# Phi for four tiles at once in split fp32r, products ahead of scores, and thirteen nearly equal column widths in a non-local attention block

## The edit

- Phi and g are projected for four tiles at once, in one period out of four. Phi comes of fp32r halves of the weights and of x, in six matmuls of 512 columns; g stays in plain fp32, four tiles one after the other. ScalarE rounds x and takes phi's high part out of PSUM, GpSimd makes x's low part, VectorE phi's low part.
- In each step the products of tile T-2 now stand ahead of the scores of tile T.
- The 6400 columns are cut into twelve widths of 492 and one of 496; a step's two widths start each at a PSUM bank of its own.
- The low part of the probabilities is written over the scores; SBUF places are given by hand.
- In the head the strips of theta use the product PSUM pairs, the scores of tile 0 follow strip by strip, and two matmuls run on ones before the weights are in. w_theta, w_phi, w_g and w_out are loaded by the SP queue.
- In the last tile the probabilities are rounded in eight pieces, and the spare input blocks are loaded over theta_lo.

The core of the diff (pair_use numbers the uses of the PSUM pairs in the order of walk; the moved loads and the numbering of semaphores are left out):

```diff
...
+    WIDTH = N // (2 * STEPS - 1) // 4 * 4
+    assert BANK >= N - 2 * (STEPS - 1) * WIDTH > 0
     CHUNK_STEPS = ((0,), (1, 2), (3, 4), (5, 6))
     CHUNKS = len(CHUNK_STEPS)
     assert [j for steps in CHUNK_STEPS for j in steps] == list(range(STEPS))
     PROJ_AT = 4
     RECIP_AT = 3
-    USES = STEPS + 1
+    WARM = (512, 384)
+    GROUP = 4
+    GROUPS = B * TILES // GROUP
+    GCOLS = GROUP * P
...
         theta_hi = sb("theta_hi", [CI, N], f32r)
+        theta_lo_at = place[0]
         theta_lo = sb("theta_lo", [CI, N], f32r)
         y_sum = sb("y_sum", [CI, N])
+        scores_at = [place[0] + i * N * 4 for i in range(2)]
         scores = [sb(f"scores{i}", [P, N]) for i in range(2)]
+        probs_lo = [sb(f"probs_lo{i}", [P, N], f32r, over=scores_at[i]) for i in range(2)]
         probs_hi = sb("probs_hi", [P, N], f32r)
-        probs_lo = sb("probs_lo", [P, N], f32r)
         stage = sb("stage", [P, STAGES, KC, HALF])
-        x_tile = [sb(f"x_tile{i}", [P, KC, P]) for i in range(2)]
-        phi_full = sb("phi_full", [CI, P])
-        phi_hi = [sb(f"phi_hi{i}", [CI, P], f32r) for i in range(2)]
-        phi_lo = [sb(f"phi_lo{i}", [CI, P], f32r) for i in range(2)]
-        g_full = [sb(f"g_full{i}", [P, CI]) for i in range(2)]
+        x_group = sb("x_group", [P, KC, GCOLS])
+        x_hi = sb("x_hi", [P, KC, GCOLS], f32r)
+        x_lo = sb("x_lo", [P, KC, GCOLS], f32r)
+        w_phi_hi = sb("w_phi_hi", [P, KC, CI], f32r)
+        w_phi_lo = sb("w_phi_lo", [P, KC, CI], f32r)
+        phi_hi = [sb(f"phi_hi{i}", [CI, GCOLS], f32r) for i in range(2)]
+        phi_lo = [sb(f"phi_lo{i}", [CI, GCOLS], f32r) for i in range(2)]
+        g_full = [sb(f"g_full{i}", [P, GCOLS]) for i in range(2)]
...
+            return j * 2 * WIDTH
         def end(j):
-            return min(N, (j + 1) * PAIR)
+            return min(N, (j + 1) * 2 * WIDTH)
         def step_of(column):
-            return column // PAIR
+            return column // (2 * WIDTH)
+        def banks_of(j):
+            if j == STEPS - 1:
+                return [(start(j), N - start(j))]
+            return [(start(j), WIDTH), (start(j) + WIDTH, WIDTH)]
...
+        VECTOR_PIECE = 1
+        LAST_PIECES = ((0, WIDTH), (WIDTH, 2 * WIDTH)) + tuple((start(j), end(j)) for j in range(1, STEPS))
+        def pieces(U):
+            if U == LAST:
+                return LAST_PIECES
+            return tuple((start(steps[0]), end(steps[-1])) for steps in CHUNK_STEPS)
...
+        def walk(theta, project, score, products, output, close):
+            theta(0, 0)
+            project(0)
+            step = 0
+            for j in range(1, STRIPS):
+                theta(0, j)
+                while strips_before_step(step) <= j:
+                    score(0, step)
+                    step += 1
+            for j in range(step, STEPS):
+                score(0, j)
+            close(0)
+            for T in range(1, LAST + 3):
+                own, _, multiplies = runs(T)
+                if T == TILES:
+                    for i in range(STRIPS):
+                        theta(1, i)
+                for j in range(STEPS):
+                    if j == PROJ_AT and own and T % GROUP == GROUP - 1 and T < LAST:
+                        project((T + 1) // GROUP)
+                    if T == TILES + 2:
+                        for i in OUTPUT_BEFORE.get(j, ()):
+                            output(0, i)
+                    if multiplies:
+                        products(T - 2, j)
+                    if own:
+                        score(T, j)
+                    if T == TILES + 1:
+                        for i in OUTPUT_AFTER.get(j, ()):
+                            output(0, i)
+                    if is_last(T):
+                        for i in range(strips_after(j - 1) if j else 0, strips_after(j)):
+                            output(B - 1, i)
+                close(T)
...
+            def load_group(G):
+                if G:
+                    sp.wait_ge(pair_filled, projection(G - 1) + 1)
+                for i in range(0, GROUP, 2):
+                    b, t = (G * GROUP + i) // TILES, (G * GROUP + i) % TILES
+                    sp.dma_start(x_group[:, :, i * P:(i + 2) * P], xf[b, :, :, t * P:(t + 2) * P]
+                                 ).then_inc(x_group_in, 16)
...
                 for i, (stationary, moving) in enumerate(parts):
-                    for at in range(start(j), end(j), BANK):
-                        width = min(BANK, N - at)
-                        last = nc.tensor.matmul(into[:, at - start(j):at - start(j) + width], stationary[:, :],
+                    for h, (at, width) in enumerate(banks_of(j)):
+                        last = nc.tensor.matmul(into[:, h * BANK:h * BANK + width], stationary[:, :],
                                                 moving[:, at:at + width], start=i == 0, stop=i == len(parts) - 1)
                 return last
-            def project(T, par, into, signal):
-                pe.wait_ge(x_tile_in[par], (T - par) * 8 + 16)
-                for k in range(KC):
-                    nc.tensor.matmul(into[:, 0:P], w_phi[:, k, :], x_tile[par][:, k, :],
-                                     start=k == 0, stop=k == KC - 1)
-                for k in range(KC):
-                    last = nc.tensor.matmul(into[:, BANK:BANK + CI], x_tile[par][:, k, :], w_g[:, k, :],
-                                            start=k == 0, stop=k == KC - 1)
-                last.then_inc(signal, 1)
+            def project(G):
+                into = pair[projection(G) % 2]
+                if G == 0:
+                    pe.wait_ge(w_phi_ready, 1)
+                await_pair(projection(G))
+                pe.wait_ge(x_ready, G + 1)
+                parts = ((w_phi_lo, x_hi), (w_phi_hi, x_lo), (w_phi_hi, x_hi))
+                for i, (stationary, moving) in enumerate(parts):
+                    for k in range(KC):
+                        nc.tensor.matmul(into[:, 0:GCOLS], stationary[:, k, :], moving[:, k, :],
+                                         start=i == 0 and k == 0, stop=i == len(parts) - 1 and k == KC - 1)
+                for t in range(GROUP):
+                    for k in range(KC):
+                        last = nc.tensor.matmul(into[:, BANK + t * CI:BANK + (t + 1) * CI],
+                                                x_group[:, k, t * P:(t + 1) * P], w_g[:, k, :],
+                                                start=k == 0, stop=k == KC - 1)
+                last.then_inc(pair_filled, 1)
...
+            def score(T, j):
+                into, filled, drained, n = scores_of(T, j)
+                if n >= 2:
+                    pe.wait_ge(drained, n - 1)
+                if j == 0 and T % GROUP == 0:
+                    pe.wait_ge(pair_drained, projection(T // GROUP) + 1)
+                if T == 0:
+                    pe.wait_ge(head_drained, strips_before_step(j))
+                if T == TILES:
+                    pe.wait_ge(pair_drained, theta_use((end(j) - 1) // STRIP) + 1)
+                of = T // GROUP % 2
+                tile = slice(T % GROUP * P, T % GROUP * P + P)
+                parts = ((phi_lo[of][:, tile], theta_hi), (phi_hi[of][:, tile], theta_lo), (phi_hi[of][:, tile], theta_hi))
+                product(into, parts, j).then_inc(filled, 1)
+            def products(U, j):
+                par = U % 2
+                if j == 0:
+                    pe.wait_ge(g_ready, U + 1)
+                if U == LAST and j == 0:
+                    pe.wait_ge(tail_lo_ready, 1)
+                if U == LAST or chunk_of(j) is not None:
+                    pe.wait_ge(lo_ready, lo_count(U, j))
+                if U >= 1 or j >= 2:
+                    pe.wait_ge(y_added, U * STEPS + j - 1)
+                else:
+                    pe.wait_ge(head_drained, STRIPS + len(HEAD_SCORES) - 1 + j)
+                parts = ((g_lo[par], probs_hi), (g_hi[par], probs_lo[par]), (g_hi[par], probs_hi))
+                product(y_pair[y_buffer(par, j)], parts, j).then_inc(y_filled, 1)
...
+            pe.wait_ge(warm_ready, 1)
+            for width in WARM:
+                nc.tensor.matmul(y_pair[1][:, 0:width], scores[1][:, 0:P], scores[1][:, 0:width], start=True, stop=True)
+            pe.wait_ge(theta_weights_in, 16)
+            walk(theta, project, score, products, output_strip, close)
...
+            def round_x(G):
+                act.wait_ge(x_group_in, 16 * (GROUP // 2) * (G + 1))
+                nc.scalar.activation(x_hi[:, :, :], x_group[:, :, :], ACT.Copy).then_inc(x_hi_ready, 1)
+            def round_phi(G):
+                act.wait_ge(pair_filled, projection(G) + 1)
+                nc.scalar.activation(phi_hi[G % 2][:, :], pair[projection(G) % 2][:, 0:GCOLS], ACT.Identity,
+                                     bias=bias_phi[:, :]).then_inc(phi_hi_ready, 1)
...
+            round_x(0)
+            theta(0, 0)
+            act.wait_ge(weights_in, 16 * WEIGHTS)
```

(188 more changed lines are left out.)

318 lines of the change are left out of this document (74 added, 244 removed).

## What the kernel has to compute

```
theta = conv1x1(x, theta_w, theta_b)          # b, n, 128   n = 6400
phi   = conv1x1(x, phi_w, phi_b)              # b, 128, m   m = 6400
g     = conv1x1(x, g_w, g_b)                  # b, m, 128
f     = einsum('bnc,bcm->bnm', theta, phi)
p     = softmax(f, axis=1)                    # over n, for each m
y     = einsum('bnm,bmc->bnc', p, g)
out   = conv1x1(y, W_w, W_b) + x
```

## The kernel as it stood

| what | before |
|---|---|
| time, median of 3 runs | 1914.59 us (1914.17 to 1914.73) |
| the profiled execution's own time | 1913.66 us |
| its span in the trace | 1911.9 us |
| TensorE (PE) busy | 1896.1 us, 99% of the span |
| VectorE (DVE) busy | 1654.8 us, 87% |
| GpSimd (POOL) busy | 1537.1 us, 80% |
| ScalarE (ACT) busy | 1291.8 us, 68% |
| TensorE busy from 0 to 60 us | 51.81 us |
| granted TensorE clock | 1.0 of full speed, mean of the span |

### Profiler output for the unedited kernel

How to read it: one execution, slowest core, us unless ns; L and a number is a source line. 1 busy time by engine, 2 the same in 40 slices (tenths; PEclk the granted TensorE clock), 3 DMA queues, 4 the chain that set the end, 5 groups by cost and what they waited for, 6 DMA issues and landing times.

```text
span 1911.9 us, 23654 instructions
## 1 busy us (share of the span) xinstructions
PE 1896.1 (99%) x8856; PEld 1561.0 (82%) x8856; DVE 1654.8 (87%) x2550; ACT 1291.8 (68%) x918; POOL 1537.1 (80%) x603
## 2 busy tenths in 40 slices
PE   8999999999999999999999999999999999999998
PEld 5888888888888888888777888888888888888885
DVE  4888888888888888888688888888888888888887
ACT  2777777677677677677555767767767767767762
POOL 0888888888888888888466888888888888888883
PEclk9999999999999999999999999999999999999999
DMA  6000000000000000000443000000000000000106
GB/s 212 9 9 7 9 9 6 9 7 9 9 6 9 9 6 9 9 6 9 142 141 96 7 9 6 9 9 6 9 9 7 9 9 7 9 9 6 61 1 223
DMA packets 52784, 54.53 MB, mean 29 GB/s; under 512 B 3520, under 2 KB 50624, under 8 KB 52672
## 3 DMA queue, kind: packets, MB, share of 16 engines
q1 hardware_dynamic: 51136, 52.44, 8.6%
q10 hardware_dynamic: 1536, 0.59, 0.1%
HBM read 39.91 MB, written 13.11 MB: 28 GB/s over the span
## 4 chain that ended last, share of the span: by engine, by line
PE 97%; DMA 1%; DVE 1%; ACT 0%; SPq 0%; issue 0%; DVEq 0%
PE y_pair L397 44%; PE pair L397 44%; PE pair L480 2%; PE pair L409 2%; PE pair L406 2%; PE pair L422 2%; DMA out_dram<-stage 1%; ACT scores L533 0%; DVE scores L675 0%; DMA stage<-in_x_dram 0%; DMA w_theta<-in_theta_wT_dram 0%; DVE y_sum L687 0%; DVE stage L635 0%; DVE probs_lo L644 0%; DVE theta_lo L714 0%
## 5 line engine op out<-in xcount | busy, mean ns | idle before, releaser
L571 POOL TENSOR_TENSOR probs_lo<-scores,probs_hi 128x2048 fp32r<-128x2048 f32 (+2 forms) x399 | 1453.2, 3669 | 100.0 <-ACT probs_hi L508 100.0
L675 DVE TENSOR_SCALAR_CACHE_REDUCE scores<-pair 128x1024 f32<-128x1024 f32 (+1 forms) x700 | 776.4, 1109 | 125.1 <-PE pair L397 66.3
L508 ACT ACTIVATE probs_hi<-scores 128x2048 fp32r<-128x2048 f32 (+2 forms) x400 | 615.2, 1539 | 324.6 <-PE y_pair L397 321.5
L687 DVE TENSOR_TENSOR y_sum<-y_pair,y_sum 128x1024 f32<-128x1024 f32 (+1 forms) x686 | 761.2, 1110 | 79.8 <-PE y_pair L397 3.9
L533 ACT ACTIVATE scores<-scores,neg_max 128x6400 f32<-128x6400 f32 x100 | 565.9, 5659 | 4.1 <-DVE neg_max L698 4.1
L397 PE MATMUL pair<-theta_hi,phi_lo 128*128 128x512 f32 (+1 forms) x1300 | 409.5, 390 | 3.2 <-DVE scores L675 2.4
L397 PE MATMUL y_pair<-probs_hi,g_lo 128*128 128x512 f32 (+1 forms) x1300 | 400.9, 383 | 3.1 <-DVE y_sum L687 2.4
L397 PE MATMUL pair<-theta_lo,phi_hi 128*128 128x512 f32 (+1 forms) x1300 | 400.0, 383 | 0.0
L397 PE MATMUL y_pair<-probs_lo,g_hi 128*128 128x512 f32 (+1 forms) x1300 | 398.8, 382 | 0.0
L397 PE MATMUL y_pair<-probs_hi,g_hi 128*128 128x512 f32 (+1 forms) x1300 | 398.6, 382 | 0.0
L397 PE MATMUL pair<-theta_hi,phi_hi 128*128 128x512 f32 (+1 forms) x1300 | 398.3, 381 | 0.0
(11 more groups left out here) (32 smaller groups left out, 596.3 us busy)
## 6 DMA issues: line engine op xcount, KB each, us to landing
stage<-in_x_dram SPq DMA_DIRECT2D x56, 400.0 KB, 4.2
x_tile<-in_x_dram SPq DMA_DIRECT2D x100, 128.0 KB, 2.2
out_dram<-stage SPq DMA_DIRECT2D x24, 400.0 KB, 3.9
scores<-in_x_dram SPq DMA_DIRECT2D x4, 800.0 KB, 5.3
out_dram<-scores SPq DMA_DIRECT2D x4, 800.0 KB, 4.0
w_theta<-in_theta_wT_dram ACTq DMA_DIRECT2D x1, 128.0 KB, 4.3
w_phi<-in_phi_wT_dram ACTq DMA_DIRECT2D x1, 128.0 KB, 5.7
w_g<-in_g_wT_dram ACTq DMA_DIRECT2D x1, 128.0 KB, 6.2
```

Of the source, the lines that this page charges most:

```text
L508: nc.scalar.activation(chunk(probs_hi, k), chunk(scores[q], k), ACT.Copy).then_inc(hi_ready, 1)
L571: nc.gpsimd.tensor_tensor(probs_lo[:, columns], scores[q][:, columns], probs_hi[:, columns].bitcast(f32), ALU.subtract).then_inc(lo_ready, 1)
L675: nc.vector.tensor_scalar(columns_of(scores[par], j), pair[step_buffer(T, par, j)][:, 0:end(j) - start(j)], 0.0, None, ALU.add, ALU.max, a ...
L687: made = nc.vector.tensor_tensor(columns_of(y_sum, j), products_of, columns_of(y_sum, j), ALU.add)
```

## Measured

New time over old: 1.0091, so slower.

The changed kernel takes 1932.64 us, median of 4 runs (1931.50 to 1933.52), against 1914.66 us before: the ratio is 1.0091, with a 95% interval from 1.0078 to 1.0104. It is 18 us slower, where 20 us less was forecast.

The account below looks back on a forecast made before the run. TensorE was taken to bound the kernel: widths no gain, shared projections 20 us saved, tail 2 to 3 us saved, head 2 us lost, in sum about -20 us. Forecast 1894 us, from 1886 to 1904.

Parts of the forecast that it names:

- TensorE bounds the kernel, and only its own sequence counts: From 60 to 1860 us TensorE is busy 1799.93 of 1800.00 us, so only changes to its own sequence count there.
- The widths are free: In the steps, thirteen matmuls of 492 or 496 columns cost what twelve of 512 and one of 256 do: no gain.
- The rival that was named: A 492-column matmul takes as long as one of 512: 66 us lost, about 1960 us; chance of slower 0.07.
- One projection of four tiles instead of four projections saves 20 us: In the tiles, 24 projections at 3.2 us (77 us) replace 99 at 0.98 us (97 us), taking away 20 us.
- the sum: A tile's twelve groups at 1.36 us and 0.71 for the narrow step make 17.03 us, without projection.
- no new wait between the ends: Between head and tail, VectorE's drains and GpSimd's differences keep their slack, so no new wait is expected.
- The head costs 2 us: In the head, waiting for split x and weights and held-back scores, against strips overlapping with scores, lose 2 us.
- the hold-up: In the head, the first projection waits for split x and weights, and first products hold back the scores behind them.
- The tail gives 2 to 3 us: In the tail TensorE works 44.34 of 52.00 us; finer last pieces should bring 2 to 3 us.

## Review

### Why the prediction was wrong

The prediction was 20 us faster; the kernel became 18 us slower. The main cause is the column widths, a term that the prediction had set to zero. With widths of 512 and 256 restored and all else as changed, the kernel took 1911.1 us instead of 1932.6, 21.5 us less, and slightly less than the 1914.1 us of the kernel before. The other way round, the old kernel with widths of 492 and 496 alone took 1938.0 us, 23.9 us more.

**TensorE bounds the kernel, and only its own sequence counts: right.** It is busy for 1799.57 of 1800 us in the middle of the changed kernel, and from 100 us to the end its waits add up to 1.5 us, so waits do not explain the loss.

**The widths are free: wrong, and this step failed the forecast.** The prediction drew a line through two sizes, 256 and 512 columns, got 0.42 ns a column and a small fixed part, and read 492 from the line. Both sizes lie on the line, and that says nothing of those between. With no other engine computing, fp32r matmuls of 512, 384 and 256 columns came at 226.7, 173.3 and 120.0 ns, which is columns/2.4 GHz plus 13.3 ns to the tenth. Those of 492 columns came at 222.2 ns where the line has 218.3, those of 504 at 226.7, just as 512, and 512 columns whose start was moved by 4, 8 or 12 columns at 230 to 233 ns. In the changed kernel all 78 matmuls of a tile have such a width, and most such a start as well. The steady tile without a projection took 17.37 us with 492 columns and 17.06 with 512, a difference of 0.31 us; by the line, the new widths would have taken 17.04 us.

The Trainium skill, page "TensorE: Matmul & The Clock Gate", section "Back-to-back issue gap", puts the gap of a single, isolated warm matmul at columns/2.4 GHz plus 2.5 ns. By that formula, too, the new widths would have been free. The traces do not agree: at 512 columns they show 13.3 ns over columns/2.4 GHz, and the pitch follows a line only at some widths. The Trainium skill's page "SBUF — State Buffer", section "Operand start alignment", lets an fp32 operand start at any multiple of 4 bytes and says of its rule, "This is about legality, not speed". The runs fit with that: matmuls with starts moved by 16, 32 and 48 bytes ran, and at 512 columns each took 3 to 7 ns more.

**The rival that was named was nearly the right one.** It said that a matmul of 492 columns might take as long as one of 512, with 66 us lost and 1960 us. The real pitch lies half way, 222 to 223 ns between 218 and 227, and the last step has 496 columns at 228. The prediction gave slower a chance of 0.07. All that it had against this rival were the two sizes, and those could not speak against it.

**One projection of four tiles instead of four projections saves 20 us: right in kind, half in size.** The forecast was 3.2 us instead of four times 0.98. With widths of 512, four tiles take 3 x 17.06 + 20.45 = 71.63 us where four of the old kernel take 72.02: 0.39 us saved a group and not 0.7. Both terms were off. An old tile without a projection takes 17.06 us and not the 17.03 of the sum, so an old projection cost 0.95 us. The new one costs 20.45 - 17.06 = 3.39 us; beside the 492 columns it was 3.14. A projection disturbs matmuls of 512 columns more (231.0 ns on average in such a tile instead of 227.0) than those of 492 (223.0 instead of 222.2). With 512 columns the new price also holds a wait that the prediction had excluded ("no new wait between the ends"): GpSimd's low part of x, 2.44 us, delays a low part of the probabilities by about 0.2 us in front of each projection. When that piece was moved behind the others, this wait went and a wait for x took its place, and the kernel took 1916.2 us. The steady tiles between the ends gained 10 us in all. The three intervals at the change from the first image to the second lost 2.3 us of it again, 101.1 us instead of 98.8; what costs there was not looked into.

**The head costs 2 us: too little.** The first tile's maximum comes at 49.4 us with widths of 512, 50.5 with 492, and 43.4 before. An estimate from the traces of what the changed kernel adds: about 2.2 us of work that is only done earlier, three more tiles in the first projection; 3.5 us in which TensorE waits for x and w_phi to be rounded and split, idle until 14.48 us; and 2.9 us of slow clock, since behind that wait it works at a mean granted clock of 0.51 of full speed from 14.40 to 20.50 us, which is the level of 1.2 GHz instead of 2.4, and the projection takes 6.0 us there and 3.1 in the steady part. That is 8.6 us against 7.1 measured, so some 1.5 us came back elsewhere, most likely from the earlier scores; no run separates that. With widths of 512 and the projection moved behind the third strip of theta it ran in 3.5 us, and the kernel took 1908.0 us instead of 1911.1. A second pair of wait and slow clock stands behind the first maximum: the first products, now ahead of the scores, wait 2.3 us for the low part of g, and then TensorE works from 61.3 to 64.7 us at a granted clock of 0.50. In the kernel before neither is there. The prediction had named the hold-up, but no price of the clock. Even so the first two tiles take 0.6 us less than before.

**The tail gives 2 to 3 us: a little less.** From the last maximum to the end it is 45.1 us instead of 46.9, 1.8 less, and 1.1 less with widths of 512.

Together, by the spans of the traces, in us: +23.1 from the widths, +6.0 ahead of the first maximum, -0.6 in the first two tiles, -10.1 in the steady ones, +2.3 at the change of images, +0.3 in the last interval and -1.1 in the tail. That is 19.9, where the spans differ by 19.8 and the medians by 18. What stays open is the mechanism of the uneven pitch. The runs show that it lies in TensorE's own stream and that it depends on width and start. They don't show which step of 128, 256 or another number of columns is the grid, since starts off multiples of 512 but on multiples of 128 were not tried, nor why 492 columns moved by 12 come faster (220.1 ns) than from the aligned starts (222.2).

### What to carry to other kernels

Where TensorE bounds a kernel, blocks of 512 columns with the odd piece at the end are the first thing to try: here twelve of 512 and one of 256 beat thirteen nearly equal ones by 1.1%. A cost line through two sizes says nothing of the sizes between them; a few dozen matmuls of the size in question, timed alone, would have shown it before the change. And a preparation chain put ahead of a matmul that TensorE would otherwise be ready for can be paid twice, with the wait (3.5 us here) and with the slow clock behind it (2.9 us).

### What the runs showed of the hardware that was not expected

- fp32r matmuls with a weight load each: 226.7, 173.3 and 120.0 ns at 512, 384 and 256 columns, constant to 1 ns once a block has settled. At 488 columns the mean is 225.9, 9.2 over the line, and single pitches reach 242.
- After a block of narrow matmuls, or one wait, the pitch of 512 columns does not return at once: behind six of 256 it goes 233, 236, 228, 233, 231 and then 226 to 227 ns.
- A start off the aligned ones can also help: 492 columns came at 222.2 ns from starts 0 and 512, at 220.1 moved by 12 columns and at 222.2 moved by 16.
- The disturbance repeats: in the old kernel with widths of 492 to within 1 ns from tile to tile, in the changed one to within 3 ns from one group of four tiles to the next, and also with TensorE alone. It is a pattern, not noise.
